# Transposing the first head's probabilities between the halves of the output projection, with both heads' scores behind the first weighing of the values

## The diff under test

In a step that has an output projection, the transposition of the first head's probabilities moves from behind that projection (and behind `beside_first`) to the middle of it, after two of its four sequences. The scores of both heads, which stood one behind the first and one behind the second transposition with its weighing, come together behind the first weighing. What is computed, and on what engine, stays the same.

```diff
                     for b in range(GB):
+                        if b == 2 and live(2):
+                            transpose_probs(s, 0, live)
                         for h in range(2):
                             last = nc.tensor.matmul(
                                 acc[b // 2][:, (b % 2) * D:(b % 2 + 1) * D], z_t[h][:, b, :],
                                 wo[:, 2 * r + h, :], start=(r == 0 and b % 2 == 0 and h == 0),
                                 stop=(r == PAIRS - 1 and h == 1), skip_group_check=True)
                     last.then_inc(wo_done, 1)
                 beside_first(g, p, live)
-                for h in range(2):
-                    if live(2):
-                        transpose_probs(s, h, live)
-                        if h == 1:
-                            weigh_values(s, p, 0, first)
-                    if live(1):
-
-                        if h == 0:
-                            pe.wait_ge(rot_dve, s * 4)
-                            pe.wait_ge(rot_pool, s * 4)
+                if live(2):
+                    if not live(3):
+                        transpose_probs(s, 0, live)
+                    transpose_probs(s, 1, live)
+                    weigh_values(s, p, 0, first)
+                if live(1):
+                    pe.wait_ge(rot_dve, s * 4)
+                    pe.wait_ge(rot_pool, s * 4)
+                    for h in range(2):
                         if live(2):
                             pe.wait_ge(s_taken, s * 2 - 4 + h + 1)
                         for b in range(GB):
```

## What the kernel has to compute

```python
def _L0_attn_ref(normalized_resid_pre, W_Q, b_Q, W_K, b_K, W_V, b_V, W_O, b_O):
    # 16 heads of 128, d_model 256
    Q = jnp.einsum('btc,ncd->btnd', x, W_Q) + b_Q
    K = jnp.einsum('btc,ncd->btnd', x, W_K) + b_K
    V = jnp.einsum('btc,ncd->btnd', x, W_V) + b_V
    Q = _apply_rope(Q, cos, sin)
    K = _apply_rope(K, cos, sin)
    scores = jnp.einsum('bqnd,bknd->bnqk', Q, K) / math.sqrt(d_head)
    scores = jnp.where(causal[None, None], scores, -jnp.inf)
    probs = jax.nn.softmax(scores, axis=-1)
    z = jnp.einsum('bnqk,bknd->bqnd', probs, V)
    return jnp.einsum('bqnd,ndm->bqm', z, W_O) + b_O
x = x + _L0_attn_ref(_layernorm(x, axis=-1), ...)
x = x + _L0_xattn_ref(_layernorm(x, axis=-1), ...)
x = x + _L0_ffn_ref(_layernorm(x, axis=-1), ...)
```

## Where the time went without the edit

| what | us |
|---|---|
| median of three runs | 1110.51 (1106.92 to 1111.64) |
| the profiled execution | 1108.96, span 1107.2 |
| TensorE (PE) busy | 988.5 (89% of the span) |
| VectorE (DVE) busy | 790.8 (71%) |
| GpSimd (POOL) busy | 452.4 (41%) |
| ScalarE (ACT) busy | 366.4 (33%) |

### Its profile

The page is one execution under the profiler, slowest core; times in us unless marked ns, Lnnn a source line. Parts: engine busy times, 40 slices in busy tenths (PEclk is TensorE's granted clock), DMA queues, the critical chain, the costliest instruction groups (busy, mean ns, idle before and its releaser), DMA issues.

```text
span 1107.2 us, 17430 instructions
## 1 busy us (share of the span) xinstructions
PE 988.5 (89%) x5605; PEld 869.7 (79%) x5605; DVE 790.8 (71%) x1594; ACT 366.4 (33%) x1064; POOL 452.4 (41%) x388
## 2 busy tenths in 40 slices
PE   3889999899998989998989999767999399999985
PEld 2678788788888878887878988556888299999974
DVE  4867877778786778877777887496555266666649
ACT  2053534342223433332442333212223144444420
POOL 1323424266523347532445552340674434444420
PEclk9899999999998999999999999886998699999998
DMA  8758868977213321113212100450221233333346
GB/s 290 275 222 340 328 247 341 410 273 260 100 58 115 114 77 62 54 57 115 101 72 76 59 1 1 194 254 0 90 97 55 98 109 122 117 117 119 120 167 257
DMA packets 50488, 165.02 MB, mean 149 GB/s; under 512 B 6528, under 2 KB 19456, under 8 KB 49376
## 3 DMA queue, kind: packets, MB, share of 16 engines
q1 hardware_dynamic: 43536, 144.88, 35.5%
q0 software_dynamic: 6864, 19.01, 4.8%
HBM read 84.77 MB, written 79.10 MB: 148 GB/s over the span
## 4 chain that ended last, share of the span: by engine, by line
PE 60%; DVE 25%; issue 6%; POOL 3%; ACT 2%; DMA 2%; SPq 1%; DVEq 0%; POOLq 0%
PE bank L484 6%; PE bank L457 5%; PE bank L459 5%; PE bank L458 5%; PE bank L651 5%; DVE turn L1237 5%; PE bank L631 4%; PE bank L751 4%; PE bank L753 4%; PE bank L752 4%; DVE rot L1265 4%; DVE rot L1260 3%; PE bank L821 3%; PE bank L823 3%; POOL xs L1149 3%
## 5 line engine op out<-in xcount | busy, mean ns | idle before, releaser
L1103 POOL TENSOR_TENSOR rot<-turn 64x512 f32<-64x512 f32 x64 | 82.8, 1294 | 295.9 <-DVE turn L1237 292.9
L1237 DVE SCALAR_TENSOR_TENSOR turn<-bank,bqk,trig 128x1024 f32<-128x1024 f32 x128 | 160.5, 1281 | 59.8 <-PE bank L459 56.1
L1156 POOL DMA_INDIRECT picks<-ysb,pick_at x79 | 76.7, 971 | 115.5 <-DVE ysb L1560 111.3
L457 PE MATMUL bank<-xt_hi,w_hi 128*128 128x512 f32 x256 | 107.7, 421 | 14.6 <-DVE turn L1237 11.3
L942 ACT COPY v<-bank 128x512 f32<-128x512 f32 x64 | 36.8, 576 | 247.0 <-PE bank L459 247.0
L631 PE MATMUL bank<-wo,z_t 128*128 128x256 f32 x512 | 115.9, 379 | 1.4 <-ACT z_t L968 1.4
L631 PEld LDWEIGHTS bank<-wo,z_t 128*128 128x128 f32 x512 | 94.9, 190 | 13.4 <-ACT z_t L968 1.7
L930 ACT ACTIVATE prob<-prob,negmax 128x128 f32<-128x128 f32 x256 | 99.5, 391 | 17.8 <-DVE negmax L1249 17.7
L459 PE MATMUL bank<-xt_hi,w_lo 128*128 128x512 f32 x256 | 101.7, 397 | 0.0
L458 PE MATMUL bank<-xt_lo,w_hi 128*128 128x512 f32 x256 | 101.3, 396 | 0.0
L1125 POOL TENSOR_TENSOR kv<-c_t,v_t 128x512 f32<-128x512 f32 x64 | 73.6, 1167 | 62.8 <-PE bank L524 40.5
(11 more groups left out here) (186 smaller groups left out, 2402.6 us busy)
## 6 DMA issues: line engine op xcount, KB each, us to landing
xs<-zeros SPq DMA_DIRECT2D x12, 3696.0 KB, 16.6
w_hi<-w_dram SPq DMA_DIRECT2D x24, 768.0 KB, 4.3
w_lo<-w_dram SPq DMA_DIRECT2D x24, 768.0 KB, 6.7
xe<-xs SPq DMA_DIRECT2D x79, 132.0 KB, 2.1
yk<-picks SPq DMA_DIRECT2D x16, 512.0 KB, 6.8
raw<-in_wqkv SPq DMA_DIRECT2D x16, 384.0 KB, 4.4
w_dram<-w_hi SPq DMA_DIRECT2D x8, 768.0 KB, 6.0
w_dram<-w_lo SPq DMA_DIRECT2D x8, 768.0 KB, 7.5
```

What stands on the lines that cost most here:

```text
L457: nc.tensor.matmul(o, lh, rh, start=(i == 0), stop=False)
L1103: nc.gpsimd.tensor_tensor(rot[m][0][0:64, :], turn[m][0][0:64, :], turn[m][3][0:64, :], ALU.subtract).then_inc(rot_pool, 1)
L1237: last = nc.vector.scalar_tensor_tensor(turn_all[m][:, 2 * i:2 * i + 2, :], qk_bank[2 * m + i][:].unsqueeze(1).to_broadcast([128, 2, GT]), ...
```

## On the chip

Change in run time: +6.8%.

The changed kernel takes 1184.66 us (median of four runs, 1181.61 to 1186.92) against 1109.31 us before: a ratio of 1.068 (95% interval 1.064 to 1.071), slower by 75 us where 37 had been forecast. The profiled execution has a span of 1179.8 us against 1107.2.

What follows compares the result with a forecast made beforehand. TensorE was taken to set the pace in attention, with VectorE mostly waiting for its projections. The terms 63 - 12.9 - 2.9 - 10 gave about +37 us, 1148 us, with a range of 1130 to 1160.

Steps and rivals of the forecast that it cites:

- The main cause: Middle of the output projection: the first transposition waits 2.1 us for GpSimd's scaling in about 30 steps, 63 us.
- The first step that failed: TensorE's work: called unchanged; the new wait entered the sum as 30 x 2.1 = 63 us.
- The second step that failed: Attention steps: the one new wait named was the transposition's for GpSimd's scaling, about 2.1 us each time.
- The third step that failed: Scores and second transposition: the change was to remove waits of 12.9 us and 2.9 us.
- 12.9 us of waits for the rotation: Scores, one transposition and one weighing later: no longer meet the rotation wait, 12.9 us over 18 waits.
- 2.9 us for VectorE's scaling of the second head: Second transposition: its 2.9 us of waits for VectorE's scaling go too.
- The fourth: what would be absorbed: TensorE's later waits take in their steps' delay, about 5 x 2 = 10 us.
- five later waits: Three waits for the rotation's products and two at the cross stage's turn back, absorbing about 10 us.
- The two at the turn back of the cross stage: Two TensorE waits of 3.7 us at the cross stage's turn back, each to take in its step's delay.
- The three of 2.8 us for the rotation's products: Three later TensorE waits of 2.8 us for the rotation's products, each to take in its step's delay.
- The other way out that it named: GpSimd's scaling comes ahead of the projection's middle: no new wait, about 1095 us; chance of faster 0.05.

## Afterwards

### Why the prediction had the cause right and about half the size

**The main cause: the transposition in the middle of the output projection waits for GpSimd.** TensorE stood there for GpSimd's scaling of the first head's probabilities, 65.4 us in 32 waits against 5.2 us in 6 before. With that wait alone taken out of the changed kernel (the transposition turned a constant tile) it took 1134.9 instead of 1184.7 us. With the scores in their old places the move of the transposition cost 63 us (1172.9), and without the wait 3 us (1112.5, against 1109.5). The prediction said so, and sized the wait well: about 30 waits of 2.1 us, 63 us, from the scaling's end 3.8 us after the projection's start; the trace has 1.9 to 2.3 us in 29 of 31 steps, and 60 us more than before. The Trainium skill's page "PSUM — Partial Sum Buffer" (Engine vs sequencer instructions) says that matmuls start and complete in program order; the trace agrees: the second half of the projection, whose operands were ready, starts at 122.47 us, behind the transposition of 121.98.

**The first step that failed: a wait was counted by its length alone.** The prediction summed waits and took every matmul to last as long as before. TensorE's busy time rose from 988.5 to 1005.9 us for the same matmuls. In one step the first half of the projection took 1.89 us, then TensorE stood for 1.96 us, and the second half took 3.35 us; the granted clock was 1.00 ahead of the wait's end and 0.59 over the four microseconds behind it, which means that most of them ran at 1.2 instead of 2.4 GHz. Needless matmuls put into the wait, which left the transposition as late as it was, brought the second half back to 1.89 us and the time down by 22.4 us, to 1162.3. The page "TensorE: Matmul & The Clock Gate" of the Trainium skill (Part 1: The HAM clock gate) puts it as "the default state is throttled, and activity releases the throttle"; the granted clock of 0.59 behind that wait, and the 1.89 us with work in it, agree. Not every wait was followed by the lower clock: in 17 of the 31 steps the second half took its 1.89 us.

**The second step that failed: one new wait was looked for, and there were two.** The second transposition needs the bank that ScalarE empties of the first. The prediction left ScalarE's program out. In it the copies for the cross stage stand ahead of that copy, and TensorE feeds them only after the projection; so an early transposition is not copied early. Before, the first head's scores stood between the two transpositions and covered most of this. Now TensorE waited 12.9 us in 10 waits. With ScalarE's copy put ahead of those others, the kernel took 1159.1 us, 25.6 us less: the wait and 10.4 us of slow matmuls that went with it.

**The third step that failed: the moved scores were booked as a gain.** They were to save 12.9 us of waits for the rotation and 2.9 us for VectorE's scaling of the second head. The first came to 8.8 us, as one wait of 4.1 us, in a step that has no projection, stayed; the second to 1.8 us. But the move alone, with the transposition in its old place, made the kernel slower, 1143.2 us, and on top of the moved transposition it cost another 11.8 (1184.7 against 1172.9). The scores had given VectorE and ScalarE time between the two transpositions; without them the second one waited 30.5 us for VectorE's scaling and 9.5 us for ScalarE's copy. In the changed kernel the wait for VectorE's scaling is hidden (1.1 us), because TensorE already comes late through its wait for GpSimd. With that wait taken away, the other waits at the second transposition rose from 14.0 to 30.1 us; so that gave back 49.8 us there, and 60.4 us with the scores in their old places.

**The fourth: what would be absorbed.** The prediction let five later waits take in 10 us. The two at the turn back of the cross stage did: their 7.3 us are gone. The three of 2.8 us for the rotation's products did not: that line is 11.3 us before and after. The rows of the first of these steps, before and after (ScalarE's last copy of the weighed values, and the matmul at which TensorE had waited):

```profile
213.33 0.59 ACT L968 COPY z_t<-bank 128x512 f32<-128x512 f32 x1 [1.31 <-PE bank L484]
...
220.22 0.50 PE L457 MATMUL bank<-xt_hi,w_hi 128*128 128x512 f32 x1 [2.80 <-DVE turn L1237]
```

```profile
235.82 0.59 ACT L969 COPY z_t<-bank 128x512 f32<-128x512 f32 x1 [2.09 <-PE bank L484]
...
242.71 0.80 PE L457 MATMUL bank<-xt_hi,w_hi 128*128 128x512 f32 x1 [2.82 <-DVE turn L1238]
```

From the one to the other it is 6.89 us both times, and so in the other two steps: ScalarE takes a square root behind that copy, and VectorE needs it for the normalisation ahead of the products. The copy itself follows TensorE's weighing (L484). So TensorE waits there for a chain that starts at its own work, and a delay ahead of it passes on whole. This is read from the rows; no run tested it. A wait takes in a delay only where its other side isn't delayed by the same thing.

The sum as it should have been read from the two traces: +60.2 for GpSimd, +12.1 for ScalarE's copy, -8.8 for the rotation, -1.8 for VectorE's scaling, -7.3 absorbed, +17.4 of longer matmuls: +71.8, of the 72.6 us by which the span grew. The forecast was +37; the two terms that it did not have, 12.1 for the copy and 17.4 for longer matmuls, make most of the difference. The other way out that it named, a scaling that comes earlier once the scores have moved, did not happen: in the step at 118 us it ends 3.79 us after the projection's start, as it did before.

### What to carry to other kernels

Before an instruction is moved ahead on an engine that runs in order, look up in the trace when its last operand is ready, and count the difference once for every step; and before it is moved away, ask whom its old place gave time. A wait of the matmul engine may cost more than its length: look at the granted clock and the duration of the matmuls behind it. To free a bank early helps only if the engine that empties it gets there early too, so read that engine's order as well.

### What the runs showed of the hardware

Waits of TensorE of 1.9 to 2.3 us, with matmuls ahead of them and behind them, were followed by 1.2 GHz in 14 of 31 steps; the second halves of the projection alone grew by 19.6 us through it (140.6 us busy, against 121.0 for the same split matmuls in the run with the wait filled). Why it is those 14 stays open. The length of the wait alone does not decide it: the other steps had waits of up to 2.2 us, and with ScalarE's copy put ahead the waits for GpSimd were the same 65.4 us, while TensorE was busy for 10.4 us less.

VectorE was slower beside a long instruction of GpSimd. With the wait for GpSimd taken away from the changed kernel, an addition of the rotation on VectorE took 0.69 us at 286.48 us, where GpSimd was idle, and 2.73 us at 308.38, beside GpSimd's addition of the constant (2.68 us):

```profile
286.48 0.69 DVE L1269 TENSOR_TENSOR rot<-turn 64x512 f32<-64x512 f32 x1
...
306.22 0.69 DVE L1269 TENSOR_TENSOR rot<-turn 64x512 f32<-64x512 f32 x1
...
306.33 1.47 POOL L1091 TENSOR_TENSOR prob<-prob,rtotal 128x512 f32<-128x512 f32 x1 [0.90 <-DVE rtotal L1256]
...
307.88 2.68 POOL L1100 TENSOR_TENSOR x<-x,const 128x1024 f32<-128x1024 f32 x1
...
308.38 2.73 DVE L1269 TENSOR_TENSOR rot<-turn 64x512 f32<-64x512 f32 x1
```

Not every overlap did so: the same addition at 306.22 began just ahead of GpSimd's scaling and still took 0.69 us. The 2.73 us come back in one step of each of the four groups, and there VectorE's scaling ends late and the second transposition waits for it, 1.7 to 1.9 us. No run took GpSimd's addition away, so the cause is read from the rows alone.
